# Finding each expert's tokens with one-hots of 128 slots and four columns in place of 64 slots and eight, in a kernel of two mixture-of-experts layers around an attention layer

## The chip, the core and the metric

The kernel runs on one core of a Trainium2 chip. The time is the device time of one launch in microseconds (us); lower is better. The time before is the median of three runs.

## The reference, cut to what matters

The input is 4096 tokens of 256 numbers. Three layers follow one another, each on a layernorm of the running x. The first and the third are the same mixture of experts, the second is an attention in chunks of 128 tokens, which the change doesn't touch.

```python
def ffn(hidden):                                    # 4096 x 256
    scores = softmax(flat_x @ gate_w.T).T           # 16 experts x 4096 tokens
    topk_weight, topk_idx = lax.top_k(scores, 512)  # each expert takes its 512 best tokens
    xg = flat_x[topk_idx]                           # gathered, expert by expert
    h = gelu(xg @ Wg.T) * (xg @ Wu.T)               # hidden width 1024
    eo = (h @ Wd.T) * topk_weight
    out = zeros.at[topk_idx].add(eo)                # scattered back
    shared = (gelu(x @ Sg.T) * (x @ Su.T)) @ Sd.T   # hidden width 512, all tokens
    return out + shared

x = x + 0.5 * ffn(layernorm(x))
x = x + attention(layernorm(x))
x = x + 0.5 * ffn(layernorm(x))
```

## The kernel before, in words

Every engine runs an instruction stream written out by hand; semaphores join them. There is no planner: an engine does its instructions in the order of the code and stops at each wait until it is met.

A mixture-of-experts layer has three parts. `ffn_prepare` normalises and turns the tokens in blocks of 512. `ffn_shared_and_route` computes the shared expert in 8 blocks of 4 units (n counts 32 units) and, beside it, the routing: a search for each expert's threshold, then ranks, then the first expert's tokens. In its last 16 units a step number k runs from 0. `ffn_experts` goes over 16 experts (e) of 8 units (u) each, and a unit is 128 of the 1024 hidden numbers, for the expert's 512 tokens.

One unit on TensorE is `up(u)` (12 matmuls of 512 columns, gate half first, then the other half) and then `down(u-1)` (12 of 256 columns), all by line 117. Behind `up(u)`, ScalarE computes the gelu (L367), VectorE the product (L374), the rounded high part (L381) and the low part (L390). `down(u)` waits for that low part, and stands in TensorE's order behind `up(u+1)`. Then VectorE takes `weights_low` (L941), the low part of the weights six units ahead, which waits for ScalarE's high part of the same weights (L899).

An expert's 512 tokens are found from their ranks 0 to 511. A rank is split into a column and a slot. For each of the 32 tiles of 128 tokens there is a one-hot of the slot (`onehot`, L306, in four pieces of 8 tiles) and a code (`code`, L293 to L298) that holds, in the token's column, its row and its tile. `find` (L313) multiplies the one-hots with the codes, 32 matmuls that add up in one PSUM bank: the one-hot is the stationary operand, 64 columns wide, and the code the moving one, 16 wide. The result lies on 64 partitions with 8 columns. The gather wants 128 partitions with 4 columns, so `copy` (L321) takes it out of PSUM, `place` (L328, L329) multiplies it with two placing matrices in float32, and `index` (L333, L335) copies that out and computes the token number, 128 times the tile plus the row. GpSimd then gathers by it (L859), four indirect DMAs, and TensorE turns the gathered tokens (L992).

For expert e+1 this is spread over the units of expert e:

- u = 0: VectorE makes `code` and two pieces of `onehot` ahead of its product
- u = 1: two more pieces ahead of its product
- u = 2: TensorE runs `find` behind `down(1)`
- u = 3: VectorE `copy` ahead of its product, TensorE `place` behind `down(2)`
- u = 4: VectorE `index`, ahead of its product
- u = 6: TensorE's turns; u = 7: VectorE's and ScalarE's parts of the turned tokens

The last expert of a layer has no next one, so the loop holds 15 of these a layer, 30 in all. The first expert's tokens are found once a layer in the shared part: steps k = 4 and 5 compute the column of each rank (L769, three comparisons in each), k = 5 also column, slot and their roundings (L771 to L774), k = 6 and 7 the code and the one-hots, k = 9 `find` and `copy`, k = 10 `place` and `index`, k = 12 the turns.

Of the kernel before, what the change touches and what calls it, by code (L numbers as in the profile page):

```python
# [155 lines left out]
HALF = P // 2  # L156
COLS = CAP // HALF
# [118 lines left out]
class Finder:  # L276
# [6 lines left out]
    def __init__(self, m, con, r):  # L283
        self.con, self.r = con, r
        self.made, self.hit, self.found, self.copied, self.placed, self.read, self.idx_ready = (
            m.sem(n) for n in ("onehot_made", "code_hit", "found", "found_copied", "placed", "placed_read", "idx_ready"))

    def code(self, dve, x, n):

        at_least(dve, self.found, n)  # L290
        wide = [P, NT, COLS]
        col = self.r.COL[:, bass.ds(x, 1), :].rearrange("p a t -> p (a t)").unsqueeze(2).broadcast_to(wide)
        dve.tensor_tensor(self.r.HIT[:], col, self.con["cols"].unsqueeze(1).broadcast_to(wide),  # L293
                          ALU.is_equal).then_inc(self.hit, 1)
        dve.wait_ge(self.hit, n + 1)
        dve.tensor_tensor(self.r.CODE[:, :, :, 0], self.r.HIT[:], self.con["row"].unsqueeze(2).broadcast_to(wide),
                          ALU.mult).then_inc(self.made, 1)
        dve.tensor_tensor(self.r.CODE[:, :, :, 1], self.r.HIT[:], self.con["tile"].unsqueeze(2).broadcast_to(wide),  # L298
                          ALU.mult).then_inc(self.made, 1)

    def onehot(self, dve, x, n, k):

        at_least(dve, self.found, n)
        sl = slice(k * self.PIECE, (k + 1) * self.PIECE)
        wide = [P, self.PIECE, HALF]
        dve.tensor_tensor(self.r.ONEHOT[:, sl, :], self.con["slots"].unsqueeze(1).broadcast_to(wide),  # L306
                          self.r.SLOT[:, bass.ds(x, 1), sl].rearrange("p a t -> p (a t)").unsqueeze(2)
                          .broadcast_to(wide), ALU.is_equal).then_inc(self.made, 1)

    def find(self, pe, n, bank):  # L310
        pe.wait_ge(self.made, (self.PIECES + 2) * (n + 1))
        for t in range(NT):
            ins = pe.matmul(bank[0:HALF, 0:2 * COLS], self.r.ONEHOT[:, t, :],  # L313
                            self.r.CODE[:, t, :, :].rearrange("p k v -> p (k v)"), start=t == 0, stop=t == NT - 1)
        ins.then_inc(self.found, 1)

    def copy(self, dve, n, bank):
        dve.wait_ge(self.found, n + 1)
        at_least(dve, self.placed, n)

        dve.tensor_copy(self.r.FOUND[:].rearrange("p h c v -> p c h v"),  # L321
                        bank[0:HALF, 0:2 * COLS].rearrange("p (c h v) -> p c h v", h=2, v=2)).then_inc(self.copied, 1)

    def place(self, pe, n, bank):

        pe.wait_ge(self.copied, n + 1)
        half = [self.r.FOUND[:, h].rearrange("p c v -> p (c v)") for h in range(2)]
        pe.matmul(bank[:, HALF:HALF + COLS], self.con["ident"][0:HALF, :], half[0], start=True, stop=False)  # L328
        pe.matmul(bank[:, HALF:HALF + COLS], self.con["upper"], half[1], start=False, stop=True).then_inc(self.placed, 1)  # L329

    def index(self, dve, n, bank, q):
        dve.wait_ge(self.placed, n + 1)
        dve.tensor_copy(self.r.PLACED[:].rearrange("p c v -> p (c v)"), bank[:, HALF:HALF + COLS]).then_inc(self.read, 1)  # L333
        dve.wait_ge(self.read, n + 1)
        dve.scalar_tensor_tensor(self.r.IDX[q][:], self.r.PLACED[:, :, 1], float(P), self.r.PLACED[:, :, 0], ALU.mult,  # L335
# [247 lines left out]
def ffn_shared_and_route(nc, m, con, r, p, hid, acc, expert_w, table):  # L583
# [59 lines left out]
    def tensor(pe):  # L643
# [32 lines left out]
        for n in range(1, NB * US):  # L676
# [13 lines left out]
            if k == AT_FIND + 1:  # L690
                fd.place(pe, 0, RP[0])
            if k == AT_TURN:

                r.wait_gathered(pe, 0, 1)
                pe.wait_ge(fd.read, 1)
# [6 lines left out]
    def vector(dve):  # L702
# [34 lines left out]
        def step(k):  # L737
# [21 lines left out]
            if k == 3:  # L759
# [6 lines left out]
                rc.step(dve.tensor_scalar(COL[:], RANK, float(HALF + 1), None, ALU.is_ge))  # L766
            if k in (4, 5):
                for c in range(2, 5) if k == 4 else range(5, COLS):
                    rc.step(dve.scalar_tensor_tensor(COL[:], RANK, float(c * HALF + 1), COL[:], ALU.is_ge, ALU.add))  # L769
            if k == 5:  # L770
                rc.step(dve.tensor_copy(r.COL[:].rearrange("p e t -> p (e t)"), COL[:]))  # L771
                rc.step(dve.scalar_tensor_tensor(RANK, COL[:], -float(HALF), RANK, ALU.mult, ALU.add))
# [45 lines left out]
def ffn_experts(nc, m, con, r, p, s, hid, acc, expert_w, table):  # L818
# [118 lines left out]
    def vector(dve):  # L937
# [21 lines left out]
        def body(i, last):  # L959
            for q in range(2):  # L960
                e = 2 * i + q
                final = last and q == 1
                for u in range(UE):
# [7 lines left out]
                    if u == 3 and not final:  # L971
                        fd.copy(dve, e, TP[0])
# [13 lines left out]
    def tensor(pe):  # L986
        def transposes(x, q, k):
            r.wait_gathered(pe, q, k)
            pe.wait_ge(fd.read, x)
# [12 lines left out]
        def body(i, last):  # L1002
            for q in range(2):
                e = 2 * i + q
                final = last and q == 1
                for u in range(UE):
# [17 lines left out]
                    if u == 3 and not final:  # L1024
                        fd.place(pe, e, TP[0])
# [10 lines left out]
class Resident:  # L1036


    def __init__(self, m, dma_sems, layer):
# [142 lines left out]
def attention(nc, name, con, sems, old, x_in, out, w_in, bias_in, row_bias_in, pairs, pair_rows, q_rows, k_rows):  # L1182

    with ExitStack() as ctx:
# [588 lines left out]
        def _(pe):  # L1773
# [221 lines left out]
            for n in range(NC):  # L1995
# [6 lines left out]
CONSTANTS = [("ident", (P, P), F32), ("same", (P, P), F32), ("prior", (P, P), F32), ("slots", (P, HALF), BF16),  # L2002
             ("cols", (P, COLS), BF16), ("upper", (HALF, P), F32), ("row", (P, 1), F32), ("tile", (P, NT), F32),
# [90 lines left out]
```

## Time and profile before

| | us |
|---|---|
| median of 3 runs (lowest, highest) | 2056.37 (2052.96, 2058.46) |
| the profiled execution, its own time | 2055.59 |
| its span, first to last instruction | 2053.5 |
| busy: TensorE matmuls, weight loads | 1919.4 (93%), 1698.7 (83%) |
| busy: VectorE, ScalarE, GpSimd | 1424.7 (69%), 775.8 (38%), 444.1 (22%) |
| mean granted TensorE clock | 0.977 of full speed |
| one-hots (L306), 128 instructions | 82.2 |
| code (L293, L296, L298), 32 each | 13.4, 14.5, 14.0 |
| find (L313), 1024 matmuls, their busy time | 37.7 |
| place (L328, L329), 64 matmul records each | 12.3, 11.7 |

Times are from one profiled execution. Records of matmuls overlap, since they are pipelined: what one more matmul costs is read from the distance between starts, not from its own duration. In a timeline each row gives the start, the time from the start of the first to the end of the last instruction of the row, the engine, the line of the kernel, the operation, what it writes and reads, the shape and the count; in brackets stands the idle time ahead of it and what ended it. PE is TensorE's matmuls, PEld its weight loads, DVE is VectorE, ACT is ScalarE, POOL is GpSimd. On a matmul's row 128*64 means 64 stationary columns on 128 rows, and 128x16 a moving operand 16 wide.

### The profile page before, as it was taken

How to read it: one execution, taken by the hardware profiler on the slowest of the kernel's cores; microseconds unless marked ns; L12 is line 12 of the kernel's file. 1: busy time of each engine (PE TensorE's matmuls, PEld its weight loads, DVE VectorE, ACT ScalarE, POOL GpSimd, SP SyncE). 2: the span in 40 equal slices, each digit the busy share in tenths (PEclk: the TensorE clock that was granted, in tenths of full speed). 3: DMA queues.
4: the chain of work that ended last, by engine and by line, in shares of the span. 5: the costliest groups of instructions: out<-in, count | busy, mean ns of one | idle time of the engine just before them, and what ended most of it. 6: DMA issues, size and time to landing. Idle time of an engine off the chain costs nothing. (4 is left out here: it accounts for less than half of the span.)

```text
span 2053.5 us, 35937 instructions
## 1 busy us (share of the span) xinstructions
PE 1919.4 (93%) x12476; PEld 1698.7 (83%) x12476; DVE 1424.7 (69%) x3036; ACT 775.8 (38%) x1356; POOL 444.1 (22%) x353
## 2 busy tenths in 40 slices
PE   5999999999999995799999995999999999999996
PEld 4888888888888884699999984787888888888885
DVE  6675767767677673778777656676676777767773
ACT  6333433333333331344444435433333333333331
POOL 0001132322323233011111110000132232332322
PEclk9999999999999997899999997999999999999998
DMA  7423344444444433734544405522444344443531
GB/s 232 109 38 66 109 123 115 117 116 108 123 114 116 116 86 77 183 98 136 145 132 123 115 28 181 152 32 55 109 114 121 105 124 116 113 120 104 124 108 21
DMA packets 154366, 227.09 MB, mean 111 GB/s; under 512 B 23892, under 2 KB 102292, under 8 KB 154004
## 3 DMA queue, kind: packets, MB, share of 16 engines
q1 hardware_dynamic: 120804, 182.51, 29.8%
q0 software_dynamic: 33024, 43.01, 12.1%
q8 instruction: 62, 1.02, 0.2%
q14 instruction: 44, 0.36, 0.1%
q10 hardware_dynamic: 432, 0.20, 0.1%
HBM read 170.09 MB, written 63.44 MB: 114 GB/s over the span
## 5 line engine op out<-in xcount | busy, mean ns | idle before, releaser
L117 PE MATMUL f_bank<-f_xth,f_w_part 128*128 128x512 f32 x2560 | 869.7, 399 | 0.0
L117 PEld LDWEIGHTS f_bank<-f_xth,f_w_part 128*128 128x128 f32 x2560 | 481.2, 188 | 97.8
L117 PEld LDWEIGHTS f_bank<-f_w_part,f_h_part 128*128 128x128 f32 x3840 | 503.0, 189 | 45.9 <-ACT f_xn_or_y L1106 10.4
L117 PE MATMUL f_bank<-f_w_part,f_h_part 128*128 128x256 f32 x3840 | 516.5, 284 | 12.1 <-DVE f_h_part L390 7.7
L117 PE MATMUL f_bank<-f_xtl,f_w_part 128*128 128x512 f32 x1280 | 502.6, 393 | 0.0
L367 ACT ACTIVATE f_x_or_hidden<-f_bank 128x512 f32<-128x512 f32 x320 | 191.9, 600 | 678.3 <-PE f_bank L117 678.3
L374 DVE TENSOR_TENSOR f_x_or_hidden<-f_x_or_hidden,f_bank 128x512 f32<-128x512 f32 x320 | 219.0, 684 | 296.0 <-ACT f_x_or_hidden L367 167.1
L117 PEld LDWEIGHTS f_bank<-f_xtl,f_w_part 128*128 128x128 f32 x1280 | 240.8, 188 | 37.4
L941 DVE TENSOR_TENSOR f_w_part<-f_w_raw,f_w_part 128x768 fp32r<-128x768 f32 x248 | 236.0, 952 | 36.7 <-ACT f_w_part L899 36.6
L390 DVE TENSOR_TENSOR f_h_part<-f_x_or_hidden,f_h_part 128x512 fp32r<-128x512 f32 x320 | 221.4, 692 | 29.8 <-ACT f_h_part L383 14.0
L899 ACT ACTIVATE f_w_part<-f_w_raw 128x768 fp32r<-128x768 f32 x248 | 209.1, 844 | 0.0
L859 POOL DMA_INDIRECT f_gathered<-table,f_index x120 | 124.2, 1035 | 223.6 <-DVE f_index L335 182.6
L869 POOL DMA_INDIRECT x_after_ffn<-f_route_or_out,f_index x60 | 106.2, 1771 | 277.6 <-ACT f_route_or_out L912 246.0
L869 POOL DMA_INDIRECT out<-f_route_or_out,f_index x60 | 105.9, 1765 | 277.0 <-ACT f_route_or_out L912 246.2
L1882 PE MATMUL at_heads_ps<-at_v,at_probs_t 128*128 128x102 f32 (+5 forms) x1024 | 134.9, 276 | 3.4 <-DVE at_heads L1654 1.9
L1882 PEld LDWEIGHTS at_heads_ps<-at_v,at_probs_t 128*128 128x128 f32 x1024 | 128.8, 196 | 7.4 <-issue 6.4
L381 DVE CAST f_h_part<-f_x_or_hidden 128x512 fp32r<-128x512 f32 x256 | 112.9, 441 | 8.8
L1451 ACT ACTIVATE at_probs_t<-at_scores_t 128x512 f32<-128x512 f32 x128 | 76.3, 596 | 103.0 <-PE at_scores_t L1841 103.0
L1389 POOL TENSOR_TENSOR at_inter<-at_inter,at_inter_max 128x512 f32<-128x512 f32 (+2 forms) x32 | 25.0, 780 | 315.5 <-DVE at_inter_max L1636 315.5
L383 ACT ACTIVATE f_h_part<-f_x_or_hidden 128x512 fp32r<-128x512 f32 x64 | 40.4, 632 | 123.2 <-DVE f_x_or_hidden L374 123.2
L1615 DVE TENSOR_REDUCE at_minus_max<-at_scores 128x4 f32<-128x512 f32 x128 | 82.0, 681 | 1.2 <-PE at_scores L1824 1.2
L1841 PE MATMUL at_scores_t<-at_q_stack,at_k_stack 100*128 100x128 f32 x512 | 82.1, 284 | 0.6 <-ACT at_probs_t L1451 0.6
(205 smaller groups left out, 1932.2 us busy)
## 6 DMA issues: line engine op xcount, KB each, us to landing
f_w_raw<-in_expert_w SPq DMA_DIRECT2D x248, 384.0 KB, 3.0
at_k_stack<-k_rows SPq DMA_DIRECT2D x189, 64.0 KB, 2.6
at_q_stack<-q_rows SPq DMA_DIRECT2D x21, 512.0 KB, 7.5
table<-f_xn_or_y SPq DMA_DIRECT2D x16, 512.0 KB, 4.2
q_rows<-at_q_part SPq DMA_DIRECT2D x32, 256.0 KB, 2.6
k_rows<-at_k_part SPq DMA_DIRECT2D x32, 256.0 KB, 8.7
f_x_or_hidden<-in_x SPq DMA_DIRECT2D x8, 512.0 KB, 6.7
x_after_ffn<-f_xn_or_y POOLq DMA_DIRECT2D x8, 512.0 KB, 5.9
```

The source lines that it names most:

```text
L117: ins = pe.matmul(out, lhs[a], rhs[b], start=first and n == 0, stop=last and n == 2, skip_group_check=True)
L367: self.nc.scalar.activation(self.GEL[u % 2][:], self.GP[u % 2][:], ACT.Gelu).then_inc(self.gelu_done, 1)
L374: dve.tensor_tensor(self.HF[u % 2][:], self.GEL[u % 2][:], self.UP[u % 2][:], ALU.mult).then_inc(self.hf_ready, 1)
L381: ins = engine.tensor_copy(self.HP[u % 2][0][:], self.HF[u % 2][:])
L390: engine.tensor_tensor(self.HP[u % 2][1][:], self.HF[u % 2][:], self.HP[u % 2][0][:].bitcast(F32), ALU.subtract).then_inc(self.ready, 1)
L859: pool.indirect_dma_start(XG[q][:, t, :], None, table, bass.IndirectOffsetOnAxis(IDX[q][:, t:t + 1], 0)).then_inc(gathered[q], 16)
L869: pool.indirect_dma_start(acc, bass.IndirectOffsetOnAxis(IDX[q][:, t:t + 1], 0), EO[q][:, t, :], None, compute_op=ALU.add).then_inc(scatte ...
L899: nc.scalar.activation(W[0][:, place(u), :], WR[:, u % RAW, :], ACT.Copy).then_inc(w_hi, 1)
L941: dve.tensor_tensor(W[1][:, place(u), :], WR[:, u % RAW, :], W[0][:, place(u), :].bitcast(F32), ALU.subtract).then_inc(w_lo, 1)
L1615: dve.tensor_reduce(NM[:, :, 2 * i:2 * i + 2].rearrange("q a p -> q p a"), S[i % 2][:].rearrange("q (p a k) -> q p a k", a=2, k=P), AX_X, ...
L1841: ins = pe.matmul(ST[:, q * P:(q + 1) * P], KB[0:SHIFTED, j, h // 2, h % 2, :], QE[s][0:SHIFTED, h // 2, j * P:(j + 1) * P], start=True, s ...
L1882: ins = pe.matmul(OB[:, h * (HD + 1):e * (HD + 1)], PT[j % 2][i][:, q * P:(q + 1) * P], V[s][:, j, h:e, :].rearrange("p h d -> p (h d)"), ...
```

## The change

The one-hot covers 128 slots, and there are 4 columns in place of 8. The result of `find` then lies on 128 partitions with 4 columns, which is the form the gather wants. `copy` and `place` are gone, on VectorE and TensorE, with their waits and semaphores; `index` reads the result of `find` from PSUM. It stays where it was in the experts (u = 4), and in the routing it stands at k = 9 in place of 10. The column of each rank takes 3 comparisons in place of 7. One-hots are twice as wide and codes half as wide; `find` has as many matmuls as before.

```diff
-HALF = P // 2
-COLS = CAP // HALF
+COLS = CAP // P
...
     def onehot(self, dve, x, n, k):
...
-        wide = [P, self.PIECE, HALF]
+        wide = [P, self.PIECE, P]
...
     def find(self, pe, n, bank):
         pe.wait_ge(self.made, (self.PIECES + 2) * (n + 1))
         for t in range(NT):
-            ins = pe.matmul(bank[0:HALF, 0:2 * COLS], self.r.ONEHOT[:, t, :],
+            ins = pe.matmul(bank[:, 0:2 * COLS], self.r.ONEHOT[:, t, :],
                             self.r.CODE[:, t, :, :].rearrange("p k v -> p (k v)"), start=t == 0, stop=t == NT - 1)
         ins.then_inc(self.found, 1)

-    def copy(self, dve, n, bank):
+    def index(self, dve, n, bank, q):
         dve.wait_ge(self.found, n + 1)
-        at_least(dve, self.placed, n)
-
-        dve.tensor_copy(self.r.FOUND[:].rearrange("p h c v -> p c h v"),
-                        bank[0:HALF, 0:2 * COLS].rearrange("p (c h v) -> p c h v", h=2, v=2)).then_inc(self.copied, 1)
-
-    def place(self, pe, n, bank):
-
-        pe.wait_ge(self.copied, n + 1)
-        half = [self.r.FOUND[:, h].rearrange("p c v -> p (c v)") for h in range(2)]
-        pe.matmul(bank[:, HALF:HALF + COLS], self.con["ident"][0:HALF, :], half[0], start=True, stop=False)
-        pe.matmul(bank[:, HALF:HALF + COLS], self.con["upper"], half[1], start=False, stop=True).then_inc(self.placed, 1)
-
-    def index(self, dve, n, bank, q):
-        dve.wait_ge(self.placed, n + 1)
-        dve.tensor_copy(self.r.PLACED[:].rearrange("p c v -> p (c v)"), bank[:, HALF:HALF + COLS]).then_inc(self.read, 1)
-        dve.wait_ge(self.read, n + 1)
-        dve.scalar_tensor_tensor(self.r.IDX[q][:], self.r.PLACED[:, :, 1], float(P), self.r.PLACED[:, :, 0], ALU.mult,
+        found = bank[:, 0:2 * COLS].rearrange("p (c v) -> p c v", v=2)
+        dve.tensor_copy(self.r.ROW[:], found[:, :, 0]).then_inc(self.hit, 1)
+        dve.wait_ge(self.hit, 2 * (n + 1))
+        dve.scalar_tensor_tensor(self.r.IDX[q][:], found[:, :, 1], float(P), self.r.ROW[:], ALU.mult,
                                  ALU.add).then_inc(self.idx_ready, 1)
...
-            if k == AT_FIND + 1:
-                fd.place(pe, 0, RP[0])
...
-                rc.step(dve.tensor_scalar(COL[:], RANK, float(HALF + 1), None, ALU.is_ge))
-            if k in (4, 5):
-                for c in range(2, 5) if k == 4 else range(5, COLS):
-                    rc.step(dve.scalar_tensor_tensor(COL[:], RANK, float(c * HALF + 1), COL[:], ALU.is_ge, ALU.add))
+                rc.step(dve.tensor_scalar(COL[:], RANK, float(P + 1), None, ALU.is_ge))
+            if k == 4:
+                for c in range(2, COLS):
+                    rc.step(dve.scalar_tensor_tensor(COL[:], RANK, float(c * P + 1), COL[:], ALU.is_ge, ALU.add))
...
-                    if u == 3 and not final:
-                        fd.copy(dve, e, TP[0])
...
-            pe.wait_ge(fd.read, x)
+            pe.wait_ge(fd.idx_ready, x)
...
-                    if u == 3 and not final:
-                        fd.place(pe, e, TP[0])
...
-        self.ONEHOT = m.sb("onehot", [P, NT, HALF], BF16)
-        self.FOUND = m.sb("found", [HALF, 2, COLS // 2, 2])
-        self.PLACED = m.sb("placed", [P, COLS // 2, 2])
+        self.ONEHOT = m.sb("onehot", [P, NT, P], BF16)
+        self.ROW = m.sb("found_row", [P, COLS])
```

VectorE, units 0 and 1 of an expert of the loop, before. `f_x_or_hidden<-f_x_or_hidden,f_bank` is the product of a unit, `f_h_part` its high and low parts, `f_w_part` the low part of weights:

```order
L293 TENSOR_TENSOR f_code_hit<-f_column,const_cols 128x256
L296 TENSOR_TENSOR f_code<-f_code_hit,const_row 128x256
L298 TENSOR_TENSOR f_code<-f_code_hit,const_tile 128x256
L306 TENSOR_TENSOR f_onehot<-const_slots,f_slot 128x512 x2
L374 TENSOR_TENSOR f_x_or_hidden<-f_x_or_hidden,f_bank 128x512
L381 CAST f_h_part<-f_x_or_hidden 128x512
L390 TENSOR_TENSOR f_h_part<-f_x_or_hidden,f_h_part 128x512
L941 TENSOR_TENSOR f_w_part<-f_w_raw,f_w_part 128x768
L306 TENSOR_TENSOR f_onehot<-const_slots,f_slot 128x512 x2
L374 TENSOR_TENSOR f_x_or_hidden<-f_x_or_hidden,f_bank 128x512
L381 CAST f_h_part<-f_x_or_hidden 128x512
L390 TENSOR_TENSOR f_h_part<-f_x_or_hidden,f_h_part 128x512
```

And the same place after the change:

```order
L292 TENSOR_TENSOR f_code_hit<-f_column,const_cols 128x128
L295 TENSOR_TENSOR f_code<-f_code_hit,const_row 128x128
L297 TENSOR_TENSOR f_code<-f_code_hit,const_tile 128x128
L305 TENSOR_TENSOR f_onehot<-const_slots,f_slot 128x1024 x2
L360 TENSOR_TENSOR f_x_or_hidden<-f_x_or_hidden,f_bank 128x512
L367 CAST f_h_part<-f_x_or_hidden 128x512
L376 TENSOR_TENSOR f_h_part<-f_x_or_hidden,f_h_part 128x512
L923 TENSOR_TENSOR f_w_part<-f_w_raw,f_w_part 128x768
L305 TENSOR_TENSOR f_onehot<-const_slots,f_slot 128x1024 x2
L360 TENSOR_TENSOR f_x_or_hidden<-f_x_or_hidden,f_bank 128x512
L367 CAST f_h_part<-f_x_or_hidden 128x512
L376 TENSOR_TENSOR f_h_part<-f_x_or_hidden,f_h_part 128x512
```

The order is the same. The three rows of the code have 128 elements a partition in place of 256, the one-hots 1024 in place of 512. TensorE, around `place` in unit 3, before:

```order
L117 MATMUL f_bank<-f_xth,f_w_part 128x512
L117 MATMUL f_bank<-f_w_part,f_h_part 128x256 x12
L328 MATMUL f_bank<-f_found,const_ident 128x8
L329 MATMUL f_bank<-f_found,const_upper 128x8
L117 MATMUL f_bank<-f_xth,f_w_part 128x512
```

and after:

```order
L117 MATMUL f_bank<-f_xth,f_w_part 128x512
L117 MATMUL f_bank<-f_w_part,f_h_part 128x256 x12
L117 MATMUL f_bank<-f_xth,f_w_part 128x512
L117 MATMUL f_bank<-f_xtl,f_w_part 128x512
L117 MATMUL f_bank<-f_xth,f_w_part 128x512 x2
```

`place` is gone from between `down(2)` and the next `up`. `find` keeps its place and its 32 matmuls, with 128 stationary columns by 8 moving ones where it had 64 by 16.

VectorE in the routing, steps k = 5 to 6, before:

```order
L374 TENSOR_TENSOR f_x_or_hidden<-f_x_or_hidden,f_bank 128x512
L390 TENSOR_TENSOR f_h_part<-f_x_or_hidden,f_h_part 128x512
L769 SCALAR_TENSOR_TENSOR f_s_equal<-f_route_or_out,f_s_equal 128x512 x3
L771 CAST f_column<-f_s_equal 128x512
L772 SCALAR_TENSOR_TENSOR f_route_or_out<-f_s_equal,f_route_or_out 128x512
L774 TENSOR_SCALAR f_slot<-f_route_or_out 128x512
L812 TENSOR_TENSOR f_w_part<-f_w_raw,f_w_part 128x768
L374 TENSOR_TENSOR f_x_or_hidden<-f_x_or_hidden,f_bank 128x512
L390 TENSOR_TENSOR f_h_part<-f_x_or_hidden,f_h_part 128x512
L293 TENSOR_TENSOR f_code_hit<-f_column,const_cols 128x256
```

and after:

```order
L753 SCALAR_TENSOR_TENSOR f_s_equal<-f_route_or_out,f_s_equal 128x512 x2
L360 TENSOR_TENSOR f_x_or_hidden<-f_x_or_hidden,f_bank 128x512
L376 TENSOR_TENSOR f_h_part<-f_x_or_hidden,f_h_part 128x512
L755 CAST f_column<-f_s_equal 128x512
L756 SCALAR_TENSOR_TENSOR f_route_or_out<-f_s_equal,f_route_or_out 128x512
L758 TENSOR_SCALAR f_slot<-f_route_or_out 128x512
L794 TENSOR_TENSOR f_w_part<-f_w_raw,f_w_part 128x768
L360 TENSOR_TENSOR f_x_or_hidden<-f_x_or_hidden,f_bank 128x512
L376 TENSOR_TENSOR f_h_part<-f_x_or_hidden,f_h_part 128x512
L292 TENSOR_TENSOR f_code_hit<-f_column,const_cols 128x128
```

The three comparisons of k = 5 are gone; code, one-hots and the cast of the columns follow in the same order.

## Rows read from the trace of the kernel before

**Rows 1.** The page, part 1: busy time, share of the span, instructions.

```profile
PE 1919.4 (93%) x12476; PEld 1698.7 (83%) x12476; DVE 1424.7 (69%) x3036; ACT 775.8 (38%) x1356; POOL 444.1 (22%) x353
```

**Rows 2.** Busy time, first expert loop; stretch, its length, PE, PEld, DVE, ACT, POOL busy, clock.

```profile
221.60:790.00 568.40, 568.40 (x3647) 499.62 (x3647) 402.92 (x681) 200.08 (x334) 168.37 (x120) 1.00 0.42 110
```

**Rows 3.** Timeline of one expert, TensorE, units 1 to 3.

```profile
508.90 1.61 PE L117 MATMUL f_bank<-f_w_part,f_h_part 128*128 128x256 f32 x12
510.35 0.40 PE L117 MATMUL f_bank<-f_xth,f_w_part 128*128 128x512 f32 x1
...
513.11 1.61 PE L117 MATMUL f_bank<-f_w_part,f_h_part 128*128 128x256 f32 x12
514.65 1.18 PE L313 MATMUL f_bank<-f_code,f_onehot 128*64 128x16 bf16 x32
...
518.63 1.61 PE L117 MATMUL f_bank<-f_w_part,f_h_part 128*128 128x256 f32 x12
...
520.71 0.50 PE L117 MATMUL f_bank<-f_xth,f_w_part 128*128 128x512 f32 x1
```

**Rows 4.** Timeline of the same expert, VectorE, units 0 and 1.

```profile
506.90 0.69 DVE L390 TENSOR_TENSOR f_h_part<-f_x_or_hidden,f_h_part 128x512 fp32r<-128x512 f32 x1
508.82 0.96 DVE L941 TENSOR_TENSOR f_w_part<-f_w_raw,f_w_part 128x768 fp32r<-128x768 f32 x1 [1.23 <-ACT f_w_part L899]
509.70 1.28 DVE L306 TENSOR_TENSOR f_onehot<-const_slots,f_slot 128x512 bf16<-128x512 bf16 x2
...
512.08 0.69 DVE L390 TENSOR_TENSOR f_h_part<-f_x_or_hidden,f_h_part 128x512 fp32r<-128x512 f32 x1
```

**Rows 5.** The next expert, unit 1: the last row of VectorE, then TensorE.

```profile
548.64 0.69 DVE L390 TENSOR_TENSOR f_h_part<-f_x_or_hidden,f_h_part 128x512 fp32r<-128x512 f32 x1
...
549.75 1.61 PE L117 MATMUL f_bank<-f_w_part,f_h_part 128*128 128x256 f32 x12
```

**Rows 6.** Groups by line, shapes apart: busy us, mean ns, idle before.

```profile
L306 DVE TENSOR_TENSOR f_onehot<-const_slots,f_slot 128x512 bf16<-128x512 bf16 x128 | 82.2, 683 | 0.0
L293 DVE TENSOR_TENSOR f_code_hit<-f_column,const_cols 128x256 bf16<-128x256 bf16 x32 | 13.4, 418 | 0.0
...
L313 PE MATMUL f_bank<-f_code,f_onehot 128*64 128x16 bf16 x1024 | 37.7, 177 | 0.0
...
L329 PE MATMUL f_bank<-f_found,const_upper 64*128 64x8 f32 x64 | 11.7, 253 | 0.0
```

**Rows 7.** The first expert's unit 1, VectorE and TensorE.

```profile
215.56 0.95 DVE L941 TENSOR_TENSOR f_w_part<-f_w_raw,f_w_part 128x768 fp32r<-128x768 f32 x1
...
218.81 0.69 DVE L390 TENSOR_TENSOR f_h_part<-f_x_or_hidden,f_h_part 128x512 fp32r<-128x512 f32 x1
...
220.05 1.61 PE L117 MATMUL f_bank<-f_w_part,f_h_part 128*128 128x256 f32 x12
```

**Rows 8.** Weight loads by line: the one-hots, and the turns of gathered tokens.

```profile
L313 PEld LDWEIGHTS f_bank<-f_code,f_onehot 128*64 128x64 bf16 x1024 | 34.8, 113 | 4.6
L992 PEld LDWEIGHTS f_bank<-const_ident,f_gathered 128*128 128x128 f32 x240 | 27.2, 140 | 0.0
```

**Rows 9.** Timeline, two other short matmuls with 128 stationary columns.

```profile
101.23 0.28 PE L647 MATMUL f_bank<-f_s_count,const_same 128*128 128x1 f32 x2
...
520.41 0.36 PE L329 MATMUL f_bank<-f_found,const_upper 64*128 64x8 f32 x2
```

**Rows 10.** Timeline of the routing, steps 4 to 7 of the first layer, three engines.

```profile
165.95 2.14 DVE L769 SCALAR_TENSOR_TENSOR f_s_equal<-f_route_or_out,f_s_equal 128x512 f32<-128x512 f32 x3
...
172.02 0.69 DVE L390 TENSOR_TENSOR f_h_part<-f_x_or_hidden,f_h_part 128x512 fp32r<-128x512 f32 x1 [0.70 <-ACT f_h_part L383]
...
172.77 1.70 PE L117 MATMUL f_bank<-f_w_part,f_h_part 128*128 128x256 f32 x12 [0.60 <-DVE f_h_part L390]
...
177.43 1.07 ACT L1106 ACTIVATE f_xn_or_y<-f_bank 128x512 f32<-128x512 f32 x2
...
178.56 1.68 PE L117 MATMUL f_bank<-f_w_part,f_h_part 128*128 128x256 f32 x12 [1.35 <-ACT f_xn_or_y L1106]
```

More of the change, by code:

```diff
@@ L284, in __init__ @@
         self.con, self.r = con, r
-        self.made, self.hit, self.found, self.copied, self.placed, self.read, self.idx_ready = (
-            m.sem(n) for n in ("onehot_made", "code_hit", "found", "found_copied", "placed", "placed_read", "idx_ready"))
+        self.made, self.hit, self.found, self.idx_ready = (
+            m.sem(n) for n in ("onehot_made", "code_hit", "found", "idx_ready"))
     def code(self, dve, x, n):
@@ L294, in code @@
                           ALU.is_equal).then_inc(self.hit, 1)
-        dve.wait_ge(self.hit, n + 1)
+        dve.wait_ge(self.hit, 2 * n + 1)
         dve.tensor_tensor(self.r.CODE[:, :, :, 0], self.r.HIT[:], self.con["row"].unsqueeze(2).broadcast_to(wide),
@@ L689, in tensor @@
                 fd.find(pe, 0, RP[0])
-            if k == AT_FIND + 1:
-                fd.place(pe, 0, RP[0])
             if k == AT_TURN:
                 r.wait_gathered(pe, 0, 1)
-                pe.wait_ge(fd.read, 1)
+                pe.wait_ge(fd.idx_ready, 1)
                 for c in range(DC):
@@ L764, in step @@
                                         RP[0][:].rearrange("p (t b e) -> p e b t", b=NB, e=E)))
-                rc.step(dve.tensor_scalar(COL[:], RANK, float(HALF + 1), None, ALU.is_ge))
-            if k in (4, 5):
-                for c in range(2, 5) if k == 4 else range(5, COLS):
-                    rc.step(dve.scalar_tensor_tensor(COL[:], RANK, float(c * HALF + 1), COL[:], ALU.is_ge, ALU.add))
+                rc.step(dve.tensor_scalar(COL[:], RANK, float(P + 1), None, ALU.is_ge))
+            if k == 4:
+                for c in range(2, COLS):
+                    rc.step(dve.scalar_tensor_tensor(COL[:], RANK, float(c * P + 1), COL[:], ALU.is_ge, ALU.add))
             if k == 5:
                 rc.step(dve.tensor_copy(r.COL[:].rearrange("p e t -> p (e t)"), COL[:]))
-                rc.step(dve.scalar_tensor_tensor(RANK, COL[:], -float(HALF), RANK, ALU.mult, ALU.add))
+                rc.step(dve.scalar_tensor_tensor(RANK, COL[:], -float(P), RANK, ALU.mult, ALU.add))
                 rc.step(dve.tensor_scalar(r.SLOT[:].rearrange("p e t -> p (e t)"), RANK, 1.0, None, ALU.subtract))
@@ L780, in step @@
             if k == AT_FIND:
-                fd.copy(dve, 0, RP[0])
-            if k == AT_FIND + 1:
                 fd.index(dve, 0, RP[0], 0)
@@ L1998, in _ @@
             output(NC - 1)
-CONSTANTS = [("ident", (P, P), F32), ("same", (P, P), F32), ("prior", (P, P), F32), ("slots", (P, HALF), BF16),
-             ("cols", (P, COLS), BF16), ("upper", (HALF, P), F32), ("row", (P, 1), F32), ("tile", (P, NT), F32),
+CONSTANTS = [("ident", (P, P), F32), ("same", (P, P), F32), ("prior", (P, P), F32), ("slots", (P, P), BF16),
+             ("cols", (P, COLS), BF16), ("row", (P, 1), F32), ("tile", (P, NT), F32),
              ("unit", (P, 1), F32), ("bits", (P, ROUNDS + 1), U32),
@@ L2074 @@
         "prior": ((p[:, None] % E == p % E) & (p[:, None] < p)).astype(f),
-        "slots": np.tile(np.arange(HALF), (P, 1)).astype(ml_dtypes.bfloat16),
+        "slots": np.tile(np.arange(P), (P, 1)).astype(ml_dtypes.bfloat16),
         "cols": np.tile(np.arange(COLS), (P, 1)).astype(ml_dtypes.bfloat16),
-        "upper": np.eye(HALF, P, HALF, dtype=f),
         "row": p.astype(f)[:, None],
```

## The prediction

> **What bounds the kernel now.** First the busy times: TensorE's matmuls fill 93% of the span, and no other engine comes near [rows 1]. Then the busy times by stage: in the first expert loop, 568.40 us long, matmuls are busy for 568.40 us [rows 2], and the second layer's loop has the same form. The reader is to see that TensorE has no idle time there, at a granted clock of 1.00, the upper level. So each instruction taken from TensorE there shortens the kernel by its full cost, each added one lengthens it, and work of VectorE costs nothing until it makes TensorE wait. How near that is, the timeline of one expert tells. `down(1)` starts at 513.11 [rows 3]; the low part it needs ends at 512.08 + 0.69 = 512.77 [rows 4]. That is 0.34 us ahead. In the next expert it is 549.75 - (548.64 + 0.69) = 0.42 us [rows 5]. The two values take turns, so I use 0.38. The hand-over itself takes some: where TensorE really stood for a low part, that ended at 172.02 + 0.69 = 172.71 and the matmul began at 172.77 [rows 10], 0.06 us. The true slack of `down(1)` is 0.32 us.
>
> **Placing products, gone.** From the start of a `down` to the next `up` it is 510.35 - 508.90 = 1.45 us; with `place` between them, 520.71 - 518.63 = 2.08 us [rows 3]. The 0.63 us go 32 times (30 in the loops, 2 in the routing), all on TensorE's full stretch: -20.2 us. VectorE's `copy` goes too; nobody waits for it then, and it counts as nothing. The same two distances bound it from both sides, since both orders stand in the trace.
>
> **One-hots, twice as wide.** 256 elements take 418 ns and 512 take 683 [rows 6], so an element costs 1.035 ns and 512 more cost 0.53 us a piece, 1.06 us for the two pieces of a unit. The code's three operations lose 128 elements each, 0.40 us. So VectorE reaches the product 0.66 us later in unit 0 and another 1.06 us later in unit 1. In unit 0 this is covered: after the low part, VectorE stood 1.23 us at `weights_low`, waiting for ScalarE's half, until 508.82 [rows 4], and that time is set by ScalarE. The low part of unit 0 ends at 506.90 + 0.69 + 0.66 = 508.25, and `down(0)` starts at 508.90 [rows 3]. So unit 1 starts on time and its growth stands alone: TensorE waits 1.06 - 0.32 = 0.74 us at `down(1)`. Behind it are `find`, the rest of the expert, and all that reads from them. VectorE is on time again by unit 3, since it is busy for 402.9 of 568.4 us [rows 2], 71%, which leaves it 1.2 us of each unit of 513.11 - 508.90 = 4.21 us [rows 3]. 28 experts of the 30: +20.7 us. The first expert of each loop lacks the cover: `weights_low` starts at 215.56 with no idle time ahead of it [rows 7], so both growths arrive, and its slack is 220.05 - (218.81 + 0.69) - 0.06 = 0.49 us: 0.66 + 1.06 - 0.49 = 1.23 us, twice: +2.5. Sum: +23.2 us. Bounds: 0 if ScalarE's cover and the slack hold more than I read; and, with no cover anywhere, 0.66 + 1.06 - 0.32 = 1.40 us in all 30, +42.
>
> **`find`, the same 32 matmuls with 128 stationary columns.** This is the price that the trace doesn't show. Today they last 1.18 us in all and one of them 0.18, so starts are (1.18 - 0.18)/31 = 32 ns apart [rows 3, 6]. The next `up` waits for the last of them, so each ns on that distance is worth 1024 ns, 1.0 us. The rows from both sides: two matmuls with 128 stationary columns already loaded ahead start about (0.28 - 0.25) = 0.03 us apart, and two that load 128 float32 columns (0.36 - 0.25) = 0.11 us [rows 9] (0.25 is how long one of them lasts [rows 6]). With 26 ns, a little under the first, `find` would gain 6 us in all; with 112 ns it would lose 82. Between them stands what a load that takes time by its columns would give: the load's record is 113 ns with 64 columns and 140 with 128 [rows 8], 27 ns more, which is 64 columns at 2.4 GHz, and would make 59 ns and +27.6 us. I take the row of this same instruction, 32 ns and no change, because it is the nearest in type and in place, and the 140 ns belong to a float32 load in which each column is twice the bytes. That leaves the 59 ns as the strongest rival.
>
> A rule of the Trainium skill bears on it (TensorE: Matmul & The Clock Gate, section on weight-path perf modes, Fast Weight Load): a load of full 128 columns in a type other than float32 gets a faster path, chosen by the compiler, and one of 64 columns does not. By it the 128 columns of bf16 cost no more than the 64 do, and the sum would be mine or a few us lower; no row of this trace has such a load. The same page (section on LDWEIGHTS) prices a load at its columns / 1.2 in ns, which speaks against the change: 53 ns before, 107 after, +55 us. Here the trace disagrees, since starts 32 ns apart leave no room for 53.
>
> **Routing.** In step k = 5 three comparisons go, 2.14 us [rows 10]; the one of k = 4 lies where VectorE waits for TensorE anyway. Code and one-hots of k = 6 add 0.66. So the product of the unit behind k = 6 comes 1.5 us earlier, and with it ScalarE's `result` (177.43), for which TensorE stood 1.35 us, after 0.60 us for the low part [rows 10]. These two waits are 1.95 us a layer; 1.5 of it goes, 3.0 us in both layers. Bounds: 0 and -3.9. One-hots of k = 7 add 1.06, but VectorE has then 1.5 in hand. The rest of the change (`index` one step earlier, three semaphores fewer, a wider constant) sits beside full units: nothing.
>
> **The sum**, against the profiled execution's own 2055.6 us (0.8 below the median of three, within their spread): -20.2 + 23.2 + 0 - 3.0 = 0. The time forecast is 2056 us.
>
> **Rivals.**
> - The load's time grows with its columns: +27.6 on `find`, 2083 us, slower. For it: 113 against 140 ns, a difference that is just 64 columns. Against: matmuls of another form start 0.03 us apart on 128 columns, if loaded ahead. It decides from a distance of 38 ns on (6.2 us over 1024).
> - The wait at `down(1)` does not come, since VectorE makes the wide one-hots at a better rate or the slack is larger: -23.2, 2032 us, faster. For it: nothing but that 71% busy leaves room. Against: the slope of two shapes [rows 6] and 0.38 us read in two experts.
> - The lateness of VectorE isn't covered in unit 0 or runs on into unit 2: up to 1.40 us in 30 experts in place of 23.2 in all, 2075 us, slower. For it: two pieces (0.68 + 0.53 each) and the code (0.42 - 0.13, three times) put 3.3 us ahead of one product. Against: 1.23 us of idle time ahead of L941.
> - `find` gets cheaper, to 26 ns: 2050 us, on the border of faster.
> - A float32-like price, 112 ns: 2138 us. bf16 halves the bytes, so hardly.
>
> That the change doesn't do what it says can be excluded as far as order goes: it takes `place` out and leaves the rest in its order.
>
> **How the numbers follow.** Forecast with its own range 2048 to 2063: 0.60, of which 0.12 is the part near 26 ns that falls below 2049.4. Column-bound load 0.24. No wait at `down(1)` 0.07. Wait not covered 0.07. Float32-like 0.02. A measurement of this kernel tells about 0.3%, 6 us, from no change. Faster: 0.12 + 0.07 = 0.19. Slower: 0.24 + 0.07 + 0.02 = 0.33, and 0.03 of the forecast's upper end, 0.36. The same: 0.45. The range runs from 2047, below the forecast's own, to 2085, so that it takes in the column-bound load at 2083; out of it remain 0.07 + 0.02 and some 0.08 of the ends.
>
> **What would show it.** In the timeline of an expert after: `down(1)` with about 0.7 us of idle time ahead, ended by the low part (L376 there), and a busy time of one-hots of about 1.21 us each, 155 us in all. `down(2)` to `up` 1.45 us. The stretch of `find` 1.1 us if its loads cost no more, 1.9 us if by columns; this one row parts the forecast from its strongest rival. The period of an expert, 36.6 us before, should be 36.7 in the one and 37.6 in the other. In the routing, one of the two waits is gone. The forecast is wrong if TensorE has no idle time in the loops, or if its wait there is over 1 us an expert.

## The result, and the profile after

The changed kernel takes 2046.31 us (median of 5 runs, 2043.89 to 2047.42), against 2057.33 us of the kernel before in the same comparison (2052.96 to 2059.44). The ratio is 0.9945, with a 95% interval from 0.9931 to 0.9960: faster by 0.4 to 0.7%. The profiled execution took 2046.31 us, 9.3 less than the profiled one before. The prediction said no change, at 2056 us, with a range from 2047. The time lies 0.7 us below that range, and a gain was forecast with a chance of 0.19 only.

| | before | after |
|---|---|---|
| median, us | 2057.33 | 2046.31 |
| span of the profiled execution | 2053.5 | 2044.5 |
| busy: TensorE matmuls, VectorE | 1919.4, 1424.7 | 1890.4, 1471.1 |
| one-hots, 128 instructions, mean ns | 683 | 1218 |
| code, three lines, mean ns | 418, 452, 439 | 283, 307, 303 |
| weight loads of `find`, mean ns | 113 | 96 |
| an expert of the loop, us | 36.63 | 36.45 |

Part 1 of the page of the changed kernel, then three of its groups by line (busy us, mean ns, idle before):

```profile
PE 1890.4 (92%) x12348; PEld 1667.7 (82%) x12348; DVE 1471.1 (72%) x2996; ACT 775.8 (38%) x1356; POOL 456.2 (22%) x353
...
L305 DVE TENSOR_TENSOR f_onehot<-const_slots,f_slot 128x1024 bf16<-128x1024 bf16 x128 | 150.5, 1218 | 0.0
...
L312 PE MATMUL f_bank<-f_code,f_onehot 128*128 128x8 bf16 x1024 | 30.7, 167 | 0.0
...
L312 PEld LDWEIGHTS f_bank<-f_code,f_onehot 128*128 128x128 bf16 x1024 | 27.8, 96 | 1.4
```

The reader is to see two things beside [rows 6, 8]. The one-hots cost what the slope of two shapes said (1218 ns against 683 + 530). And a load of 128 columns of bf16 is recorded shorter, 96 ns, than one of 64 was, 113.

The timeline of the changed kernel, TensorE, for the expert of [rows 3], and the `find` two experts on:

```profile
510.38 1.68 PE L117 MATMUL f_bank<-f_w_part,f_h_part 128*128 128x256 f32 x12 [0.76 <-DVE f_h_part L376]
511.90 0.96 PE L312 MATMUL f_bank<-f_code,f_onehot 128*128 128x8 bf16 x32
515.57 1.61 PE L117 MATMUL f_bank<-f_w_part,f_h_part 128*128 128x256 f32 x12
...
519.79 1.61 PE L117 MATMUL f_bank<-f_w_part,f_h_part 128*128 128x256 f32 x12
...
584.80 0.96 PE L312 MATMUL f_bank<-f_code,f_onehot 128*128 128x8 bf16 x32
```

and its VectorE, units 0 and 1, to be held beside [rows 4]:

```profile
503.92 0.69 DVE L376 TENSOR_TENSOR f_h_part<-f_x_or_hidden,f_h_part 128x512 fp32r<-128x512 f32 x1
505.18 0.96 DVE L923 TENSOR_TENSOR f_w_part<-f_w_raw,f_w_part 128x768 fp32r<-128x768 f32 x1 [0.56 <-ACT f_w_part L881]
506.05 2.35 DVE L305 TENSOR_TENSOR f_onehot<-const_slots,f_slot 128x1024 bf16<-128x1024 bf16 x2
508.32 0.68 DVE L360 TENSOR_TENSOR f_x_or_hidden<-f_x_or_hidden,f_bank 128x512 f32<-128x512 f32 x1
509.04 0.56 DVE L367 CAST f_h_part<-f_x_or_hidden 128x512 fp32r<-128x512 f32 x1
509.63 0.69 DVE L376 TENSOR_TENSOR f_h_part<-f_x_or_hidden,f_h_part 128x512 fp32r<-128x512 f32 x1
```

`down(1)` now has idle time ahead of it, 0.76 us, ended by the low part. In unit 0 the idle time of VectorE at `weights_low` shrank from 1.23 to 0.56 us, so it took in the growth of unit 0, as forecast. `find` lasts 0.96 us in place of 1.18. An expert takes (584.80 - 511.90)/2 = 36.45 us. Before it was 36.63 (514.65 [rows 3] to 587.92, and halved).

**Where the 9 us of the span came from**, by distances between starts in the two traces:

| step | one, us | times | sum |
|---|---|---|---|
| placing gone: `down` to the `up` behind it, and that `up` 0.10 shorter | -0.73 | 32 | -23.3 |
| `find`, start to next `up` (1.11 to 0.82) | -0.29 | 32 | -9.3 |
| wait at `down(1)`, by the time from the start of `up(2)` (2.76 to 3.60 or 3.67; 3.51 in the second and the last expert of a loop) | +0.85 | 28 | +23.9 |
| waits in the first expert of a loop | +1.3 | 2 | +2.6 |
| the `down` ahead of `find` and the `up` behind it, a little shorter | -0.02 | 32 | -0.7 |
| routing, start of the first `find` (-1.5 and -1.6) | -1.6 | 2 | -3.2 |

That makes -10.0 us in the stages that the change touches, against -9.0 of the span. The attention, which it doesn't touch, made up for some of it: from its first to its last matmul it took 427.0 us before and 428.5 after, and from 424.1 to 430.9 in the profiles of the experiments below. The stages that are left give -0.4. Differences of some us between whole times say little here; the distances in the loops agree from profile to profile to a few hundredths.

The -9.3 us of `find` have two parts. The 31 distances between its starts shrank from 32.3 to 25.5 ns, 6.8 us in 32 `find`; and the `up` behind starts 0.03 us after the last of them in place of 0.11, 2.6 us. The second part goes with the stationary width as well: in the experiments below the `up` starts 0.10 us after a `find` that ends on 64 or 32 columns, and 0.03 us after one with 128, at either width of the moving operand.

### The profile page after: what moved, and what is told of

It reads as the page before. It is cut to its first block and busy times, and to the rows that moved or that the text cites. A ratio compares the mean times of both kernels' runs of the same rounds, so it can differ in the third digit from the quotient of the medians.

```text
span 2044.5 us, 35624 instructions
## 1 busy us (share of the span) xinstructions
PE 1890.4 (92%) x12348; PEld 1667.7 (82%) x12348; DVE 1471.1 (72%) x2996; ACT 775.8 (38%) x1356; POOL 456.2 (22%) x353
## 5 line engine op out<-in xcount | busy, mean ns | idle before, releaser
L851 POOL DMA_INDIRECT x_after_ffn<-f_route_or_out,f_index x60 | 111.2, 1854 | 266.7 <-ACT f_route_or_out L894 235.9
L851 POOL DMA_INDIRECT out<-f_route_or_out,f_index x60 | 110.9, 1848 | 266.9 <-ACT f_route_or_out L894 236.1
L305 DVE TENSOR_TENSOR f_onehot<-const_slots,f_slot 128x1024 bf16<-128x1024 bf16 x128 | 150.5, 1218 | 0.0
```

Source lines behind the costliest of these rows:

```text
L851: pool.indirect_dma_start(acc, bass.IndirectOffsetOnAxis(IDX[q][:, t:t + 1], 0), EO[q][:, t, :], None, compute_op=ALU.add).then_inc(scatte ...
```

## Experiments

Theory after the result: the loops are bound by TensorE, and the change is a sum of four terms there: placing, `find`, the waits at `down(1)`, and the routing. A load of all 128 columns of bf16 is cheaper than one of 64, and this made the gain. Rivals: `find` gained by its narrower moving operand; placing cost by its waits, not by its matmuls; the wait at `down(1)` isn't due to the wide one-hots.

**What sets the distance of the matmuls of `find`.** Three kernels, each the changed one with `find` rewritten. The first does two passes of 64 stationary columns:

```diff
-            ins = pe.matmul(bank[:, 0:2 * COLS], self.r.ONEHOT[:, t, :], ...
+        for a, z in ((0, 64), (64, 128)):
+            for t in range(NT):
+                ins = pe.matmul(bank[a:z, 0:2 * COLS], self.r.ONEHOT[:, t, a:z], ...
```

> The changed kernel, with `find` done in two passes of 32 matmuls, each with 64 of the 128 stationary columns. Theory: a load of all 128 columns of bf16 is quick by itself, and one of 64 goes column by column. Then starts of the 64-column matmuls are about 29 to 32 ns apart (32 in the kernel before, with a moving operand 16 wide), against 25.5 for 128 columns, and a `find` lasts about 64 x 0.03 = 1.9 us in place of 0.82: +35 us, 2081 us. Rival: 25.5 ns is the distance of any such pair, and the kernel before was slower only for its 16-wide moving operand: 25.5 ns, 1.6 us a `find`, +26 us, 2072 us.

It took 2084.97 us in one run, near the 2081 of the theory and far from the 2072 of the rival: from the start of a `find` to the next `up` it is 2.02 us in place of 0.82, 38 us in 32. The second has `((0, 96), (96, 128))` in the same place:

> The changed kernel, with `find` done in a pass of 32 matmuls with 96 stationary columns and a pass of 32 with the other 32. Theory (128 columns are loaded by a quicker path, fewer go one a cycle): the 96-column starts are 96/2.4 = 40 ns and some ns more apart, 43 to 46 ns, so more than the 25.5 ns of 128 columns; the 32-column ones 25 ns or less. `find` lasts 2.2 us, +1.4 us 32 times, 2091 us. Rival: the load is nowhere the limit and both passes go at 25.5 ns: 1.6 us, 2072 us.

It took 2107.72 us in one run, 17 more than expected. Each `find` cost 1.56 us more and not 1.4, 5 us in all. The larger part is the clock: right behind ten of the 32 `find`, 0.1 to 1.2 us after their end, the granted clock stood at 0.50, the lower of the two levels, for some 3 us. The `up` there takes 4.4 us to the next `down` in place of 2.87, so some 15 us in all. Ahead of nine of the ten TensorE had waited at `down(1)` and then done 2.4 us of these short matmuls; but 22 other `find` of this profile have no such stretch behind them, and what decides it stays open. In the expert loops of the other profiles the clock stayed at 1.00. The distances below are from experts at the upper level. The third has 128 columns and a moving operand 16 wide, the same 8 columns twice:

```diff
+            code = self.r.CODE[:, t, :, :].rearrange("p k v -> p (k v)").unsqueeze(1).broadcast_to([P, 2, 2 * COLS])
+            ins = pe.matmul(bank[:, 0:4 * COLS], self.r.ONEHOT[:, t, :], code, start=t == 0, stop=t == NT - 1)
```

> The changed kernel, with the moving operand of `find` 16 wide as before (the same 8 columns twice), and 128 stationary columns. It tells whether 25.5 ns between starts is due to the narrower moving operand. Theory (the load sets the distance for 64 and 96 columns, and a floor that neither sets is at 25 ns): still 25 to 26 ns, 2046 us. Rival (8 more columns at 2.4 GHz add 3.3 ns each): 29 ns, +3.5 us, 2050 us.

It took 2049.18 us in one run. By its time alone it is nearer to the rival's 2050 than to 2046, and its timeline says why: both loops take what they take in the changed kernel, to 0.1 us, and its attention is 2.4 us longer, the second routing 0.7. Of two passes of 64 columns, one `find` in the timeline and the group of the loads:

```profile
521.99 2.09 PE L315 MATMUL f_bank<-f_code,f_onehot 128*64 128x8 bf16 x64
...
L315 PEld LDWEIGHTS f_bank<-f_code,f_onehot 128*64 128x64 bf16 x2048 | 64.0, 113 | 4.3
```

Of 96 and 32 columns:

```profile
531.72 2.45 PE L315 MATMUL f_bank<-f_code,f_onehot 128*96 128x8 bf16 x64
...
L315 PEld LDWEIGHTS f_bank<-f_code,f_onehot 128*96 128x96 bf16 x1024 | 50.8, 125 | 0.0
...
L315 PEld LDWEIGHTS f_bank<-f_code,f_onehot 128*32 128x32 bf16 x1024 | 27.6, 93 | 0.6
```

Of 128 columns with 16 moving ones, one `find`:

```profile
511.56 0.96 PE L313 MATMUL f_bank<-f_code,f_onehot 128*128 128x16 bf16 x32
```

The starts in these traces are, by the median, 25 ns apart with 32 columns, 32 with 64, 45 with 96, and 25 with 128. (Where the first pass of 64 columns goes over into the second, a few starts are only 5 ns apart, so that the mean of that `find` is 30 ns.) A moving operand of 8 or of 16 makes no difference, neither with 64 columns (32 ns in both) nor with 128 (0.96 us a `find` in both). From 64 to 96 columns it is 13 ns more, which is 32 columns at 2.4 GHz. So between these two widths the distance grows by the columns, as the strongest rival of the prediction said; with 32 columns it is no shorter than 25 ns, and with 128 it is back there. The load's record goes the same way: 93, 113 and 125 ns, and then 96. The step is what these runs show, and the reason for it is not seen in them. They agree with a rule of the Trainium skill (TensorE: Matmul & The Clock Gate, weight-path perf modes): the quick load is for full 128 columns in a type other than float32. The same page of the Trainium skill, in its section on LDWEIGHTS, gives columns / 1.2 in ns, and that does not hold for starts here: 96 columns would be 80 ns, and are 45.

**What placing costs on TensorE.** The changed kernel with two float32 products in the shape of placing, which wait for nothing:

```diff
+                    if u == 3 and not final:
+                        for k_ in range(2):
+                            pe.matmul(TP[1][:, 64:72], con["ident"][0:64, :], con["ident"][0:64, 0:8],
+                                      start=k_ == 0, stop=k_ == 1)
```

> The changed kernel, with two float32 matmuls of the identity (64 rows, 128 stationary columns, 8 moving ones) behind `down(2)` in unit 3 of the experts of the loop, in the shape of the placing products but for nobody: they wait for nothing, and their result is not read. It parts the cost of placing on TensorE from its waits. Theory: 0.63 us between `down` and `up` and another 0.10 us in the `up` behind them, whose first matmuls started late in the kernel before, 0.73 us in 30 experts, +22 us, 2068 us. Rival (the 0.63 us of the prediction alone): +19 us, 2065 us. Second rival: the products were cheap and their waits for VectorE were the cost: under +10 us.

2065.68 us, ratio to the kernel before 1.0038 (1.0024 to 1.0051). That is 19 us more than the changed kernel; the intervals of the two ratios leave 13 to 25. The timeline of this kernel, with the `up` behind the products:

```profile
521.18 1.61 PE L117 MATMUL f_bank<-f_w_part,f_h_part 128*128 128x256 f32 x12
522.72 0.61 PE L1006 MATMUL f_bank<-const_ident 64*128 64x8 f32 x4
523.26 0.50 PE L117 MATMUL f_bank<-f_xth,f_w_part 128*128 128x512 f32 x1
523.59 0.39 PE L117 MATMUL f_bank<-f_xtl,f_w_part 128*128 128x512 f32 x1
...
526.12 1.61 PE L117 MATMUL f_bank<-f_w_part,f_h_part 128*128 128x256 f32 x12
527.57 0.40 PE L117 MATMUL f_bank<-f_xth,f_w_part 128*128 128x512 f32 x1
527.80 0.40 PE L117 MATMUL f_bank<-f_xtl,f_w_part 128*128 128x512 f32 x1
```

From `down` to the next `up` it is 2.08 us with them and 1.45 without, 0.63 us. The first distance inside the `up` behind them is 0.33 us where the usual one is 0.23, which is the further 0.10. An expert takes 37.18 us in place of 36.45: 0.73. So the cost of placing was its matmuls, without any wait. The trace gives 22 us for 30 experts and the time 19; that the time is nearer to the rival without the 0.10 is within what it can tell (the attention of this profile was 4.4 us shorter), and the trace decides.

**What wider one-hots cost by themselves.** The kernel before, with each piece computed twice, once for nobody:

```diff
     def onehot(self, dve, x, n, k):
...
+        ins = dve.tensor_tensor(self.r.SPARE[:, sl, :], ... ALU.is_equal)
         dve.tensor_tensor(self.r.ONEHOT[:, sl, :], ... ALU.is_equal).then_inc(self.made, 1)
```

> The kernel before, with each one-hot piece computed twice on VectorE, once into a spare tile that nobody reads. Columns, `find` and placing stay as before, so it shows what VectorE's longer work alone costs. Each piece takes 0.60 us more, 1.20 us in unit 0 and 1.20 us in unit 1, close to the 1.06 and 1.06 of the wide one-hots without the shorter codes. Theory: unit 0 is covered by the 1.15 to 1.23 us that VectorE stood at `weights_low`; unit 1 makes `down(1)` wait 1.20 - 0.32 = 0.88 us, and 0.13 us more because the cast of the high part in unit 1 then falls on an indirect DMA that GpSimd issues (0.56 us in place of 0.43, as in the changed kernel): 1.0 us in 28 experts and about 1.9 in 2, +32 us, 2090 us against 2058. Rival (the prediction's sum, without the cast): 0.88 us, +28 us, 2086 us. Second rival: work on VectorE is free below its share of 71%: 2058 us.

2098.15 us, ratio 1.0195 (1.0178 to 1.0212): 40 us slower, where 32 was expected. VectorE in unit 1, then TensorE, the same expert:

```profile
524.22 0.69 DVE L377 TENSOR_TENSOR f_x_or_hidden<-f_x_or_hidden,f_bank 128x512 f32<-128x512 f32 x1
524.93 0.56 DVE L384 CAST f_h_part<-f_x_or_hidden 128x512 fp32r<-128x512 f32 x1
525.53 0.69 DVE L393 TENSOR_TENSOR f_h_part<-f_x_or_hidden,f_h_part 128x512 fp32r<-128x512 f32 x1
...
526.27 1.70 PE L117 MATMUL f_bank<-f_w_part,f_h_part 128*128 128x256 f32 x12 [0.88 <-DVE f_h_part L393]
```

An expert takes 37.71 us in place of 36.63, 1.08 more (1.0 was expected), 30 us in 28, and the first expert of a loop 2.0 more, 4 in two. That is 34 us where the expectation had 32. The rest was left out of my sum: the one-hots of the first expert are in the routing, where they are doubled too. Its first `find` is at 186.97 us against 184.37. Of these 2.6 us the waits make 1.2. The other 1.4 come from the clock: during a wait of 2.55 us, at 179.5 us, it fell to 0.50 for some 3 us, which it doesn't do in the routing of the kernel before. The second layer shows the same, 3.0 us. For the loops the mechanism holds: VectorE at 71% makes TensorE wait when 1.2 us of work are put ahead of the product of unit 1.

**The wait undone.** The changed kernel with the pieces two, one and one in units 0, 1 and 2, and `find` one unit later:

```diff
-                    if u < 2 and not final:
-                        fd.onehot(dve, e + 1, e, 2 * u)
-                        fd.onehot(dve, e + 1, e, 2 * u + 1)
+                    if u < 3 and not final:
+                        for k in ((0, 1), (2,), (3,))[u]:
+                            fd.onehot(dve, e + 1, e, k)
...
-                    if u == 2 and not final:
+                    if u == 3 and not final:

                         at_least(pe, xlo_ready, DC * e)
                         fd.find(pe, e, TP[0])
```

> The changed kernel, with the four one-hot pieces of an expert of the loop made two in unit 0, one in unit 1 and one in unit 2 in place of two and two, and `find` behind `down(2)` in place of `down(1)`. Theory: the wide one-hots cost time only where they make `down(1)` wait (0.84 to 0.91 us in 28 experts, 0.76 and 0.58 in two places of the first expert of each loop). VectorE would reach the product of unit 1 about 1.1 us earlier and that of unit 2 about 1.1 us later, both inside their slack, and the waits go: 28 x 0.87 and up to 2 x 1.3, 25 to 27 us, 2019 to 2021 us against 2046 of the changed kernel. Rival: the wait only moves to `down(2)`, or the later `find` makes the gathered tokens late for the turns in unit 6: 2046 us or more, with idle time of TensorE in one of these places.

2017.14 us (5 runs), ratio to the kernel before 0.9800 (0.9787 to 0.9813). It beats both kernels. Busy times of the first expert loop, the changed kernel first and this one second (length, then PE, PEld, DVE, ACT, POOL busy, clock, DMA share, GB/s):

```profile
221.00:780.00 559.00, 549.23 (x3537) 480.33 (x3535) 423.67 (x663) 198.94 (x332) 174.66 (x120) 1.00 0.44 112
```

```profile
224.00:765.00 541.00, 541.00 (x3527) 477.72 (x3524) 422.72 (x659) 197.62 (x330) 169.43 (x120) 1.00 0.46 114
```

TensorE's idle time, 9.8 us in this stretch of the changed kernel, is zero here, as it was in [rows 2]; VectorE does the same work. Ahead of the stretch one wait is left, 0.60 us in unit 0 of the first expert. An expert takes 35.49 us, 0.96 less than 36.45: the 0.87 of the wait, and most of the rest is that `down(1)` and what follows run on without a new start. VectorE in units 1 and 2 of this kernel, then `find` and `index`:

```profile
498.56 1.22 DVE L305 TENSOR_TENSOR f_onehot<-const_slots,f_slot 128x1024 bf16<-128x1024 bf16 x1
499.70 0.68 DVE L360 TENSOR_TENSOR f_x_or_hidden<-f_x_or_hidden,f_bank 128x512 f32<-128x512 f32 x1
...
502.42 1.22 DVE L305 TENSOR_TENSOR f_onehot<-const_slots,f_slot 128x1024 bf16<-128x1024 bf16 x1
503.56 0.68 DVE L360 TENSOR_TENSOR f_x_or_hidden<-f_x_or_hidden,f_bank 128x512 f32<-128x512 f32 x1
...
507.64 0.96 PE L312 MATMUL f_bank<-f_code,f_onehot 128*128 128x8 bf16 x32
...
509.30 0.16 DVE L321 SCALAR_TENSOR_TENSOR f_index<-f_bank,f_found_row 128x4 uint32<-128x4 f32 x1
```

The later `find` is still before `index`, so the gather starts where it did. The kernel gained 29 us on the changed one, by the medians, where 25 to 27 were expected. The traces give 28: 28 x 0.96 is 26.9, and the first expert of each loop takes some 0.5 us less.

**The routing.** The changed kernel with three comparisons more in step k = 5, into a tile that nobody reads:

```diff
             if k == 5:
+                for c in range(3):
+                    rc.step(dve.scalar_tensor_tensor(INC, RANK, float(c * P + 1), COL[:], ALU.is_ge, ALU.add))
                 rc.step(dve.tensor_copy(r.COL[:].rearrange("p e t -> p (e t)"), COL[:]))
```

> The changed kernel, with three more comparisons of 128x512 in step k = 5 of the routing, into a tile that is no longer needed. It undoes what the change gained in the routing and nothing else. Theory: the two waits of TensorE near k = 5 to 7 come back and grow, since code and one-hots stay wide: `find` of the first expert starts about 2 us later than in the changed kernel (182.87 us), near 184.9, twice 2 us, 2050 us. Rival: the comparisons had lain beside other work, and the 1.5 us earlier `find` of the changed kernel came from something else: 182.9, 2046 us.

2057.44 us in one run, 11 more than the changed kernel. The changed kernel, then this one, TensorE in the routing of the first layer:

```profile
177.14 1.69 PE L117 MATMUL f_bank<-f_w_part,f_h_part 128*128 128x256 f32 x12 [0.66 <-ACT f_xn_or_y L1083]
...
182.87 0.96 PE L312 MATMUL f_bank<-f_code,f_onehot 128*128 128x8 bf16 x32
```

```profile
173.43 1.68 PE L117 MATMUL f_bank<-f_w_part,f_h_part 128*128 128x256 f32 x12 [0.61 <-DVE f_h_part L376]
...
179.88 2.82 PE L117 MATMUL f_bank<-f_w_part,f_h_part 128*128 128x256 f32 x12 [2.03 <-ACT f_xn_or_y L1085]
...
187.15 0.96 PE L312 MATMUL f_bank<-f_code,f_onehot 128*128 128x8 bf16 x32
```

The wait of 0.60 us for the low part of [rows 10] is gone in the changed kernel and is back here, and the one behind ScalarE's `result` is 0.66 us, against 1.35 in [rows 10] and 2.03 here. `find` starts 4.3 us later where 2 was expected. By the second wait TensorE is 2.7 us late (179.88 against 177.14). The other 1.5 us come behind it: in this execution the granted clock stood at 0.50 for two stretches of some 3 us in the routing, the second from 180.0 to 183.5 us, just behind the longest wait; the `down` there lasts 2.82 us in place of 1.69. The profile of the changed kernel has no such stretch in its routing. So the comparisons were on the path. That what they gave was 1.5 us a layer is read from the traces of before and after (`find` at 184.37 and 182.87), and not from this run, which mixes in the clock. The second layer's routing is 4.6 us longer, and the remaining 2 us of the 11 lie in the attention.

## Why the prediction was wrong, point by point

- **What bounds the kernel**: right. Every term that was measured acted through TensorE's stretch without idle time.
- **Placing, -20.2**: the place was right, the size was 3.1 us short: it measured -23.3. The distance from `down` to `up` left out that the `up` behind the products starts slowly, 0.10 us; it could have been read from the trace as the time to the next `down` (2.86 against 2.76 us).
- **`find`, 0: this step failed.** It measured -9.3 us. I took the row of the 64-column load as the value, with 26 ns as the cheap end, and weighed the column-bound rival at 0.24. The distance came out at that cheap end, 25.5 ns, and even the cheap end was priced 3 us short: -6, since it left out how soon the `up` behind can start (2.6 us). The experiments show that the rival's slope is there between 64 and 96 columns, only that it ends short of 128. Reading it, one sees why "no change" had no mechanism: 32 ns was the price of 64 columns, so the new price had to be either more (59) or that of another path. The row of the short matmuls [rows 9], which gave 0.03 us for 128 columns loaded ahead, was nearer in number, 25 ns, though it prices no bf16 load. The rule of the Trainium skill on full 128 columns (TensorE: Matmul & The Clock Gate, weight-path perf modes) named that path, and I wrote "mine or a few us lower" beside it and gave the lower end 0.12.
- **The wait at `down(1)`, +23.2**: the mechanism, the place and the cover in unit 0 were right; the size was 3 us short: the waits measured +26.5. The growth was 1.07 us as forecast. What was missing is 0.13 us of the cast in unit 1, 0.56 us in place of 0.43. In the expert of [rows 4] that cast was quick, and the slow one lay a unit later, where nobody waits for it:

```profile
511.62 0.43 DVE L381 CAST f_h_part<-f_x_or_hidden 128x512 fp32r<-128x512 f32 x1
...
514.27 0.54 DVE L381 CAST f_h_part<-f_x_or_hidden 128x512 fp32r<-128x512 f32 x1
```

- **Routing, -3.0**: right within what can be read, 1.5 us in the first layer and 1.6 in the second.
- **The sum**: -23.3 - 9.3 + 26.5 - 0.7 - 3.2 = -10.0 against 0. Two misses on terms near 23 cancel (-3.1 and +3.3), which is luck, and nearly the whole gain is the term that was taken as zero. The range ended at 2047, because the cheap end of `find` was taken as 2050 and the other terms were given no more than 3 us below it.
- **Rivals**: column-bound load at 2083 and the float32-like price fell by measurement. The cheap `find` at 2050 is what came, with a larger gain. That VectorE's lateness isn't covered fell, since `down(0)` starts without idle time and VectorE still stands 0.56 us at `weights_low`. That the wait doesn't come fell too (2032 forecast for it). The kernel that spreads the pieces is that rival made real, at 2017.

## What to carry to other kernels

When the bottleneck engine's stretch is full, count a removed step from a point before it to a point after the next step, since an instruction behind a short one can start late too. When a size moves onto a full width of the array, don't price it by the row of the narrower one: find out whether the price between them is a slope or a step, by a kernel that runs the sizes in between. And when work grows on an engine that isn't the bound, look at its lateness unit by unit and spread the pieces: here four pieces as two, one and one cost TensorE nothing but one wait of 0.60 us a loop, and as two and two 28 us more.

## What the runs showed of the hardware

- Loads of bf16 stationary operands with matmuls of 8 or 16 columns, at a granted clock of 1.00: starts 25, 32, 45 and 25 ns apart with 32, 64, 96 and 128 columns. The dearest was 96, and 128 was as cheap as 32.
- An `up` of 12 matmuls behind a group of short ones (`find`, or the float32 products) took 2.83 to 2.88 us to the next `down` in place of 2.76; its second matmul started 0.33 us after the first in place of 0.23.
- VectorE's cast from float32 to the rounded type took 0.43 us, and over 0.50 in 34 of the 256 cases of the changed kernel. All 34 overlap with an indirect DMA that GpSimd was issuing; the 166 casts that overlap with none are at most 0.48, and 164 of them 0.43. The other 56 overlap and are quick too. That the cast waits for GpSimd is a reading of this coincidence, and no run took it apart. GpSimd's side doesn't show a matching delay: the scatter beside that cast took 1.92 us in the changed kernel, but in the kernel before, the scatters beside slow casts took 1.60 as their neighbours did.
